# The combine stage of a mixture of experts: rounds of four tiles in a loop, or written out with TensorE sums

**Profiler page.** How to read it: one execution, slowest core, us unless ns; L and a number is a source line. 1 busy time by engine, 2 the same in 40 slices (tenths; PEclk the granted TensorE clock), 3 DMA queues, 4 the chain that set the end, 5 groups by cost and what they waited for, 6 DMA issues and landing times.

```text
span 664.0 us, 13743 instructions
## 1 busy us (share of the span) xinstructions
PE 540.0 (81%) x4771; PEld 396.0 (60%) x4772; DVE 367.8 (55%) x1107; ACT 312.6 (47%) x646; POOL 210.4 (32%) x439
## 2 busy tenths in 40 slices
PE   2577679999999999999999999888763399999700
PEld 1344546576566665675766666565652299999700
DVE  2443364675765768666758765646234244444375
ACT  1322635547556565565475565464210266666300
POOL 2111122232232331323343334243224334444432
PEclk9778698999999999999999999998565599999955
DMA  3899940529688697275384482454000111111041
GB/s 90 228 238 249 224 118 6 163 74 247 220 246 235 182 293 203 58 212 157 85 237 115 132 240 64 134 198 169 38 17 20 52 45 44 47 48 44 29 125 57
DMA packets 33989, 89.35 MB, mean 135 GB/s; under 512 B 6144, under 2 KB 19200, under 8 KB 33680
## 3 DMA queue, kind: packets, MB, share of 16 engines
q1 hardware_dynamic: 29776, 83.31, 44.8%
q0 software_dynamic: 2144, 4.41, 2.1%
q10 hardware_dynamic: 2016, 0.92, 0.5%
HBM read 74.91 MB, written 13.70 MB: 133 GB/s over the span
## 4 chain that ended last, share of the span: by engine, by line
PE 68%; DVE 12%; ACT 7%; issue 5%; POOL 4%; DMA 2%; SPq 1%; POOLq 0%; DVEq 0%; ACTq 0%
PE ps L529 13%; PE ps L514 11%; PE ps L749 10%; PE ps L522 7%; PE ps L756 5%; PE ps L538 3%; PE ps L650 2%; PE ps L710 2%; PE ps L725 2%; PE ps L587 1%; ACT PT L776 1%; DVE P L1079 1%; ACT c_qk L786 1%; PE ps L676 1%; PE ps L640 1%
## 5 line engine op out<-in xcount | busy, mean ns | idle before, releaser
L529 PE MATMUL ps<-big,PT 125*64 125x128 f32 x1536 | 103.0, 288 | 3.7 <-ACT w_d_qT L772 3.0
L420 POOL TENSOR_SCALAR vare<-mv 128x1 f32<-128x1 f32 x96 | 21.0, 218 | 261.0 <-DVE mv L913 261.0
L529 PEld LDWEIGHTS ps<-big,PT 125*64 125x64 f32 x1536 | 89.5, 144 | 18.4 <-issue 15.5
L776 ACT ACTIVATE PT<-ps 125x512 f32<-125x512 f32 x80 | 46.1, 596 | 56.4 <-PE ps L522 56.4
L522 PE MATMUL ps<-kc,P 128*125 128x128 f32 x384 | 63.6, 306 | 10.2 <-ACT P L812 7.6
L749 PE MATMUL ps<-big 128*128 128x128 f32 x560 | 70.3, 280 | 0.0
L749 PEld LDWEIGHTS ps<-big 128*128 128x128 f32 x560 | 67.4, 197 | 0.0
L522 PEld LDWEIGHTS ps<-kc,P 128*125 128x125 f32 x384 | 51.5, 203 | 19.2 <-ACT P L812 8.7
L422 POOL TENSOR_TENSOR rstd<-vare,minus_half 128x1 f32<-128x1 f32 x96 | 54.0, 563 | 8.0
L879 ACT ACTIVATE big<-big 128x512 f32 x70 | 40.1, 621 | 33.5 <-PE ps L749 32.9
L514 PE MATMUL ps<-big,w_b_xT 128*64 128x500 f32 x192 | 53.2, 635 | 0.0
(11 more groups left out here) (190 smaller groups left out, 987.1 us busy)
## 6 DMA issues: line engine op xcount, KB each, us to landing
big<-in_ctx_T SPq DMA_DIRECT2D x16, 1500.0 KB, 8.7
big<-in_ctx SPq DMA_DIRECT2D x16, 1344.0 KB
mbc<-mask_scaled SPq DMA_DIRECT2D x32, 375.0 KB, 5.8
routed<-zeros SPq DMA_DIRECT2D x4, 1935.0 KB, 18.6
big<-in_moe_T SPq DMA_DIRECT2D x2, 3072.0 KB, 11.1
big<-in_ctx SPq DMA_DIRECT2D x16, 156.0 KB
big<-routed SPq DMA_DIRECT2D x35, 64.5 KB, 1.8
big<-expert_out SPq DMA_DIRECT2D x16, 128.0 KB, 2.2
```

The lines of the kernel that those rows point to most:

```text
L529: m = nc.tensor.matmul(ps[HALF * b:HALF * (b + 1), 7, 0:128], PT[n][0:SP, c, HALF * b:HALF * (b + 1)], nat[i % U][0:SP, SC * b + c, :], st ...
L776: nc.scalar.activation(PT[n][0:SP, 4 * third:4 * third + 4, :].rearrange("p c t -> p (c t)"), ps[0:SP, bank, :], ACT.Identity).then_inc(s_ ...
```

**Timings so far.**

- median of 3 runs: 665.59 us (665.21 to 665.91)
- the profiled execution: 665.96 us, span 664.0 us
- PE, DVE, ACT, POOL busy: 81%, 55%, 47%, 32%
- the experts' matmuls end: 627.55 us into the span
- first gather issued; last tile scaled: 631.08 us; 658.24 us
- granted TensorE clock, 629 to 630, 630 to 631, 631 to 632: 1.00, 0.62, 0.50
- POOL, two operands of 128x128 f32 (L464, L472), mean: 479 ns, 431 ns
- POOL's last scatter of tokens ends; it next works at: 522.2 us; 534.21 us
- expert weights of 3.07 MB, issue to landing: 11.1 us

**Reference program.**

```python
x = layernorm(x + self_attention(x))
x = layernorm(x + cross_attention(x, ctx))
x = layernorm(x + linear(x))
x = layernorm(x + attention_1(x))
x = layernorm(x + cross_attention_1(x, ctx))
# L1_ffn: x is (32, 56, 128), 8 experts, top 2
weights = softmax of the two largest of x @ wg.T + bg
for e in range(8):
    g, u = x @ Wgate[e].T, x @ Wup[e].T
    out = out + (silu(g) * u) @ Wdown[e].T * weights[:, e:e + 1]
x = (x + out - mean) / sqrt(var + 1e-5)      # mean, var over the 128 channels
```

**Modification.** The loop of the combine stage is written out. SyncE issues four gathers of 3, 5, 5 and 3 tiles at once, into a buffer for all 16. GpSimd makes 32 diagonal matrices from the weights before its part of the experts' stage. TensorE sums a tile in PSUM with three matmuls: the identity with the token's row, and one diagonal with each of the two gathered rows. VectorE takes the moments from PSUM; GpSimd makes the roots and VectorE the shifts for a whole group; ScalarE scales from PSUM into the tile; SyncE stores a group with two transfers.

```diff
@@ -57,6 +57,8 @@
 LAST_LAG = 6
 STEPS = T + LAST_LAG
 
+BACK = ((0, 3), (3, 5), (8, 5), (13, 3))
+
 
 K_ID, K_HM, K_VM, K_TR, K_T8, K_LT, K_EB, K_B, K_TOK, K_PAD, K_PLACE, K_SPARE, K_END = (
     0, 128, 136, 138, 202, 266, 394, 402, 437, 438, 470, 502, 537)
@@ -198,6 +200,11 @@
         mv = sb("mv", [128, 6, 2])
         vare = sb("vare", [128, 6])
         rstd = sb("rstd", [128, 6])
+        last_st6 = sb("last_st6", [128, T, 6])
+        last_mv = sb("last_mv", [128, T, 2])
+        last_vare = sb("last_vare", [128, T])
+        last_rstd = sb("last_rstd", [128, T])
+        last_bias = sb("last_bias", [128, T])
         small = sb("small", [128, 2, 4])
         qbias = sb("qbias", [128, 1])
 
@@ -236,7 +243,8 @@
         xblkT = work(1056, 2 * 128).rearrange("p (n c) -> p n c", n=2)
         silu, hiddenT = (work(1312 + 1024 * n, 1024).rearrange("p (b h) -> p b h", b=2) for n in range(2))
         wblk = work(3360, 2048).rearrange("p (b w h) -> p b w h", b=2, w=2)
-        back, total = (work(6144 + 1024 * n, 1024).rearrange("p (n k c) -> p n k c", n=U, k=TOP) for n in range(2))
+        back = work(6144, T * TOP * C).rearrange("p (t k c) -> p t k c", t=T, k=TOP)
+        diagonals = [work(6144 + T * TOP * C, T * C).rearrange("p (t c) -> p t c", t=T), PT[0][:], PT[1][:, 0:T - SC, :]]
         ROUNDS_E = (NBLK + 1) // U
 
         block = ctx.enter_context(nc.Block())
@@ -271,12 +279,12 @@
         LN_OF = {L_A: 4, L_X0: 4, L_F: 4, L_N: 3, L_L: 3, L_X1: 4}
         rs = [sem(f"g_rs{n}") for n in range(6)]
         ga_xb, ga_o, gc_fb, gd_xb, gc_lw, gc_r2, gc_lb = sems("g", "xb o fb xbv lw r2 lb")
-        ln_st, ln_mv, ln_ve, ln_rs = sems("ln", "stats meanvar vareps rstd")
+        ln_st, ln_mv, ln_ve, ln_rs, ln_b = sems("ln", "stats meanvar vareps rstd bias")
 
         RS = group("r", "zero x2 xt xT lg pf dv scattered table")
         RN = 21
 
-        ES = group("e", "w1 xt xT g u si h dn ix y nu ex w c1 c2 x")
+        ES = group("e", "w1 xt xT g u si h dn ix y nu ex w dg c3 x")
         block_ld = [sem(f"block_loaded{n}") for n in range(U)]
         block_st = [sem(f"block_stored{n}") for n in range(U)]
         gathered = [sem(f"gathered{n}") for n in range(U)]
@@ -396,13 +404,16 @@
                 sp.wait_ge(block_st[n], 16 * len(range(n, NBLK, U)))
             sp.wait_ge(RS["zero"], Z_ALL)
 
-            def step_g(r, u):
-                i = U * r + u
-                wait(sp, ES["c2"], i - U + 1)
-                nc.sync.dma_start(back[:, u, :, :].rearrange("p k c -> p (k c)"),
-                                  expert_out[NBLK * BLK:, :].rearrange("(p t k) c -> p t (k c)", t=T, k=TOP)[:, bass.ds(i, 1), :]
-                                  .rearrange("p i c -> p (i c)")).then_inc(gathered[u], 16)
-            pipeline(sp, step_g, 0)
+            for g, (first, n) in enumerate(BACK):
+                nc.sync.dma_start(back[:, first:first + n].rearrange("p t k c -> p (t k c)"),
+                                  expert_out[NBLK * BLK:, :].rearrange("(p t k) c -> p (t k c)", t=T, k=TOP)[:, TOP * C * first:TOP * C * (first + n)]
+                                  ).then_inc(gathered[g], 16)
+            for first, n in BACK:
+                sp.wait_ge(ES["x"], first + n)
+                for b in range(2):
+                    nc.sync.dma_start(out.rearrange("(t b) n c -> b n t c", b=2)[b][:, first:first + n, :],
+                                      X[HALF * b:HALF * b + N, first:first + n, :]).then_inc(out_st, 16)
+            sp.wait_ge(out_st, 16 * 2 * len(BACK))
 
 
         @block.gpsimd
@@ -482,6 +493,12 @@
                 scatter(t)
 
 
+
+            pool.wait_ge(ES["w"], 3)
+            for d, k, first, n in ((0, 0, 0, T), (1, 1, 0, SC), (2, 1, SC, T - SC)):
+                nc.gpsimd.tensor_tensor(diagonals[d], ident.unsqueeze(1).to_broadcast([128, n, 128]),
+                                        weight[:, k, first:first + n].unsqueeze(2).to_broadcast([128, n, 128]), ALU.mult).then_inc(ES["dg"], 1)
+
             def step_e(r, u):
                 k, n = U * r + u - 3, (u - 3) % U
                 if live(k, NBLK):
@@ -493,13 +510,14 @@
                                                  ).then_inc(block_st[n], 16)
             pipeline(pool, step_e, 2, 2, ROUNDS_E)
 
-            def step_g(r, u):
-                i = U * r + u - 1
-                if live(i):
-                    pool.wait_ge(ln_ve, i + 1)
-                    v = (u - 1) % 2
-                    nc.gpsimd.tensor_tensor(rstd[:, v:v + 1], vare[:, v:v + 1], minus_half[:], ALU.pow).then_inc(ln_rs, 1)
-            pipeline(pool, step_g, 1)
+            def roots(g):
+                now = slice(BACK[g][0], sum(BACK[g]))
+                pool.wait_ge(ln_mv, sum(BACK[g]))
+                nc.gpsimd.tensor_scalar(last_vare[:, now].unsqueeze(2), last_mv[:, now, 1:2], EPS, None, ALU.add).then_inc(ln_ve, 1)
+                pool.wait_ge(ln_ve, g + 1)
+                nc.gpsimd.tensor_tensor(last_rstd[:, now], last_vare[:, now], minus_half[:].to_broadcast([128, BACK[g][1]]), ALU.pow).then_inc(ln_rs, 1)
+            for g in range(len(BACK)):
+                roots(g)
 
 
 
@@ -761,6 +779,24 @@
             pipeline(pe, step_e, 2, 2, ROUNDS_E)
 
 
+            def own_rows(i):
+                nc.tensor.matmul(ps[:, i % 8, 0:C], ident, tile(X, i), start=True, stop=False)
+
+            pe.wait_ge(ES["dg"], 3)
+            pe.wait_ge(ES["y"], NBLK)
+            for i in range(8):
+                own_rows(i)
+            for g, (first, n) in enumerate(BACK):
+                pe.wait_ge(gathered[g], 16)
+                for i in range(first, first + n):
+                    if i >= 8:
+                        pe.wait_ge(ES["x"], i - 7)
+                        own_rows(i)
+                    nc.tensor.matmul(ps[:, i % 8, 0:C], diagonals[0][:, i, :], back[:, i, 0, :], start=False, stop=False)
+                    second = diagonals[1][:, i, :] if i < SC else diagonals[2][:, i - SC, :]
+                    nc.tensor.matmul(ps[:, i % 8, 0:C], second, back[:, i, 1, :], start=False, stop=True).then_inc(ES["c3"], 1)
+
+
 
 
         @block.scalar
@@ -885,14 +921,14 @@
             pipeline(act, step_e, 1, 2, ROUNDS_E)
 
 
-            with act.Fori(0, T // 2) as i:
-                act.wait_ge(ES["x"], 2 * i + 2)
-                for b in range(2):
-                    nc.scalar.dma_start(out.rearrange("(t b) n c -> b n t c", b=2)[b][:, bass.ds(2 * i, 2), :],
-                                        X[HALF * b:HALF * b + N, bass.ds(2 * i, 2), :]).then_inc(out_st, 16)
-            act.wait_ge(out_st, 16 * T)
-
-
+            def norm(g):
+                act.wait_ge(ln_b, g + 1)
+                for i in range(BACK[g][0], sum(BACK[g])):
+                    nc.scalar.activation(tile(X, i), ps[:, i % 8, 0:C], ACT.Identity, bias=last_bias[:, i:i + 1], scale=last_rstd[:, i:i + 1]
+                                         ).then_inc(ES["x"], 1)
+
+            for g in range(len(BACK)):
+                norm(g)
 
 
         @block.vector
@@ -1173,42 +1209,27 @@
             pipeline(dve, step_e, 2, 2, ROUNDS_E)
 
 
-            def stats(v, src):
-
-                nc.vector.bn_stats(st6[:, v, :], src).then_inc(ln_st, 1)
-
-            def variance(v, n):
-
-                dve.wait_ge(ln_st, n)
-                nc.vector.memset(nudge[:, 0:1], 0.0)
-                nc.vector.bn_aggr(mv[:, v, :], st6[:, v, :]).then_inc(ln_mv, 1)
-                dve.wait_ge(ln_mv, n)
-                nc.vector.tensor_scalar(vare[:, v:v + 1], mv[:, v, 1:2], EPS, None, ALU.add).then_inc(ln_ve, 1)
-
-            def step_g(r, u):
-                i, j, l = (U * r + u - n for n in range(3))
-
-                def add(k, before_k):
-                    nc.vector.scalar_tensor_tensor(total[:, u, k, :], back[:, u, k, :], weight[:, k, bass.ds(i, 1)],
-                                                   before_k, ALU.mult, ALU.add).then_inc(ES[f"c{k + 1}"], 1)
+            def shift(g):
+
+                now = slice(BACK[g][0], sum(BACK[g]))
+                dve.wait_ge(ln_rs, g + 1)
+                nc.vector.scalar_tensor_tensor(last_bias[:, now].unsqueeze(2), last_mv[:, now, 0:1], -1.0, last_rstd[:, now].unsqueeze(2),
+                                               ALU.mult, ALU.mult).then_inc(ln_b, 1)
+
+            def moments(i):
                 if live(i):
-                    dve.wait_ge(gathered[u], 16 * (r + 1))
-                    dve.wait_ge(ES["w"], 3)
-                    wait(dve, ES["x"], i - U + 1)
-                    add(0, tile(X, i))
-                if live(j):
-                    dve.wait_ge(ES["c2"], j + 1)
-                    stats((u - 1) % 2, total[:, (u - 1) % U, 1, :])
-                if live(i):
-                    dve.wait_ge(ES["c1"], i + 1)
-                    add(1, total[:, u, 0, :])
-                if live(l):
-                    dve.wait_ge(ln_rs, l + 1)
```

(17 more changed lines are left out.)

**Estimate beforehand.** One loop through three engines was taken to bound the last 33 us. First gather landing at 634, groups scaled near 645, 648 and 650.5, plus 5.8 us of stores, gave 656.5 us span; predicted 658 us, range 654.5 to 661.5.

**Outcome.** The edit saved 1.2% of the run time.

The changed kernel took 657.07 us (median of 4 runs, 655.30 to 657.63) against 665.4 us (664.01 to 665.91): ratio 0.9879, 95% interval 0.9859 to 0.9899, or about 8 us less. The profiled run took 655.30 us, span 653.4 us.

A forecast was written before the change was run, and what follows sets the result against it.

The forecast's parts named there:

- one loop through three engines: Combine stage before, last 33 us: one loop through three engines binds it; sixteen tiles take 25 us, 1.56 us each.
- GpSimd's root of 577 ns: Combine stage before: GpSimd's root of 577 ns follows VectorE's moments tile by tile, on the path to the end.
- The 0.9 us of issue in each step of the chain: Combine stage before: some 0.9 us of each 1.56 us tile step is issue, on the path to the end.
- four roots in place of sixteen: Combine stage: making four of GpSimd's sixteen roots, each 577 ns, shortens the path to the end.
- taking both sums and the scaling off VectorE: Combine stage: moving both sums and the scaling off VectorE leaves it 463 ns per tile and shortens the path.
- The first gather: Start of the combine stage: three times as large, it takes 3 us instead of 2.13 us, landing at 634 us.
- the transfers don't bind: Combine stage: four gathers of 2.1 MB, at the expert weights' rate, land by near 640 us and don't bind.
- The clock: TensorE after waiting 4 us for the first gather: starts at half speed, 0.45 us per source matmul against 0.24 us.
- The hand-overs: Between groups, from tile 8 on: moments, root, shift and scaling cost 2.5 to 3.5 us per group.
- The tail: After the last scaling: the stores and the end take 5.8 us as before.
- The diagonals: GpSimd before its experts' part: 4,096 columns take some 14 us; first scatter 2 us late, absorbed by four buffers.
- The other side: Slower case, 0.05: gathers land together near 641 us, TensorE stays at half clock, experts start 4 us late; 668 us.

**Why the prediction was right, and where its steps were off.**

The forecast was 658 us with a range of 654.5 to 661.5; 657.07 us was measured, against 665.4 us before. Two lengths are used below: the *stage*, from the issue of the first gather of the combine stage to the end of the last scaling, and the *tail*, from there to the end of the span. Together they went from 32.9 to 25.8 us, 7.1 us less; the forecast had 7.5.

**The main cause.** Before, VectorE set the pace. A tile held it for 1.38 us in the rounds that were written out and for 1.49 us in the looped ones, with two weighted sums, statistics, moments, a variance and a scaling back to back. The change took away the loop and most of this list. With the loops written out and nothing else changed, every tile took 1.38 us, VectorE had no gap in it, GpSimd waited 0.75 us for it, and the stage took 25.7 us, down from 27.1. With the variance moved to GpSimd as well, and gathers, roots and stores by groups, but sums and scaling still on VectorE, a tile took 1.04 us and the stage 23.0 us. Of the 7.1 us, 5.0 were there in that kernel, which uses neither TensorE nor ScalarE for any of it: 1.4 us from the loop, 2.7 from VectorE's shorter list (4.3 us from its first instruction to its last, less 1.6 us for the larger first gather) and 0.9 in the tail. The other 2.1 us came with sums on TensorE and scaling on ScalarE. No run moved the variance alone.

**That one loop through three engines binds the stage.** This was the forecast's reading of the kernel before, and it was right only in VectorE's part. GpSimd's root of 577 ns was put on the path tile by tile. With the loops written out the way from variance over root, scaling and moments to the next variance was as long as VectorE's list, and held a scaling back by some 0.05 us (0.32 us behind the sum in place of 0.27); in the looped rounds it held nothing back, and behind them the last two scalings waited for it, 0.34 and 0.66 us. The 0.9 us of issue in each step of the chain was not lost: from 655.08 to 655.98 us, for one, VectorE was at work on a sum, a scaling, moments and a variance. And VectorE had six operations per tile, not five. The one left out of the count was the variance, an instruction of 0.15 us that cost 0.23 us of VectorE's 1.38 where it stood, right behind the moments that it waits for.

**That four roots in place of sixteen count.** The forecast put this on the path; it was wrong. With sixteen variances, roots, shifts and scalings, and the rest of the change as it is, the stage took 20.6 us in one trace, not more than the 21.3 us with four; the whole kernel took 658.89 us, not told apart from 657.07. One root in four cost 1.04 us on the mean, and each group waits for it as a whole.

**That taking both sums and the scaling off VectorE is worth what they cost there.** The direction was right, the worth small. Scaling on ScalarE, with the sums on VectorE, brought the stage from 23.0 to 22.8 us: VectorE then waited 4.0 us for roots to form the shifts, which it asked for one tile behind a group's end, against 1.8 us when it scaled and asked two tiles behind. Sums on TensorE brought it from 22.8 to 21.3 us. The kernel with the sums on VectorE took 656.30 us (654.27 to 659.74), not told apart from the change's 657.07 us. So once VectorE's list was down to about 1 us per tile, the way round the engines took over.

**The first gather.** It was put at 3 us; the chain has 3.70 us, a term undersized by 0.7 us. That the transfers don't bind was right: the last was put 9 us behind the first issue (3.07 MB in 11.1 us make 7.6 us of it), and all four had landed by about 635 us, some 7 us behind it, at 380 to 420 GB/s in the busiest stretches.

**The clock.** Right in kind: TensorE's last early matmul ended at 626.6 us, the clock fell to 1.2 GHz near 630 us, and the first gathered matmuls ran at 0.43 us each in place of 0.22. Twenty more matmuls in the gap held 2.4 GHz and made the way from the first gathered matmul to the last scaling 16.1 us in place of 17.6: the half clock costs 1.5 us. The Trainium skill ("TensorE: Matmul & The Clock Gate", section "HAM oscillation — how this bites in real kernels") describes this pattern, a burst of matmuls behind a wait for a DMA that starts at half clock; this trace agrees.

**The hand-overs.** The forecast had 2.5 to 3.5 us for each; from a group's variance to its last scaling the trace has 3.6 us (639.08 to about 642.7) and 3.6 us (644.13 to about 647.7) for the groups of five and 2.6 us (646.35 to 648.94) for the last. The root is part of it: it took 0.89 us for three columns and 1.20 us for five, where one tile's took 0.57. The larger miss is between the groups of five. Their scalings were put 3 us apart, at 645 and 648 us, and came 5.0 us apart, because 2.3 us of TensorE's matmuls stood in the way once more: the tiles could be summed only when the group ahead gave its slots of PSUM back. The last group came sooner than forecast, 1.2 us behind. With the gather, this made the stage 21.3 us where the forecast had 19.4.

**The tail.** It was taken as unchanged, 5.8 us, and was 4.5 us. The stores' queue isn't the reason, as with ScalarE issuing them again it was 3.5 us; the reason stays open.

**How the terms add up.** The stage was 1.9 us longer than forecast and the tail 1.3 us shorter. The forecast's stage and stores make 650.5 + 5.8 = 656.3 us of span, for which it wrote 656.5; its 25.4 us for both lengths stand against 25.8 us measured. That the two agree so well is in part luck: a stage too short and a tail too long cancelled.

**The diagonals.** 14 us of GpSimd was forecast, by scaling up instructions of 128 columns; three instructions took 7.4 us in all (3.6 us for the first, 3.8 us for the other two), and GpSimd then had nothing to do for 4.6 us. That they hide in the experts' stage was right: from the reciprocal of the experts' weights to the first gather it took 113.4 us, and 113.5 us before.

**The other side.** The forecast's strongest way to a slower kernel asked for gathers that land together near 641 us, a clock that stays low, and 4 us lost in the experts' stage. The first gather landed 3.7 us after its issue, the clock was back by 638 us, and the experts' stage lost nothing.

**What to carry to other kernels.**

Where one engine's instructions follow each other without a gap, its list is the price of a tile; take off first what waits for its predecessor, which can cost more than its own length (here a variance of 0.15 us right behind the moments, worth 0.23 us of a tile's 1.38). Look at the way round the other engines as well: here the way over the root was as long as the list to 0.05 us, so by these figures a shorter list alone would have met it at once (no run shows it). Count the gain only down to the next bound: in the change that was the way round four engines, and the two parts that moved most arithmetic, sums to TensorE and scaling to ScalarE, were worth 1.4 and 0.2 us of stage, with the waits for the roots where these kernels have them. Grouping small operations makes one operation cheaper per tile and the hand-over longer; where the next tiles need PSUM slots that the hand-over frees, one root per tile gave a stage no longer than one per group (20.6 and 21.3 us).

**What the hardware showed that was not expected.**

GpSimd's instructions with two operands were far cheaper by the column when they were long: an addition of 128 columns took 431 ns, a multiplication of 2,048 took 3.61 us (1.8 ns per column in place of 3.4). Its power of -0.5 was 0.57 us for one column, 0.89 for three and 1.20 for five. The Trainium skill ("GPSIMD Engine Reference", section "3.1 Elementwise — side-by-side cycle accounting") has 4497 ns for an addition of 2,048 float32 columns; the multiplication here, with broadcast operands, was shorter, and the measurement decides.

While these multiplications ran, an instruction of VectorE on a single column was held up. Timeline of the kernel after, these two lines of the source alone:

```profile
518.79 3.61 POOL L499 TENSOR_TENSOR big<-kc,weight 128x2048 f32<-128x2048 f32 x1
522.35 3.75 POOL L499 TENSOR_TENSOR PT<-kc,weight 128x1536 f32<-128x1536 f32 x2
523.06 3.06 DVE L1198 TENSOR_TENSOR place<-big,kc 128x1 int32<-128x1 f32 x1
526.25 0.14 DVE L1198 TENSOR_TENSOR place<-big,kc 128x1 int32<-128x1 f32 x1
```

It took 3.06 us in place of 0.14 and ended at 526.12 us, as GpSimd finished (526.10 us). By the Trainium skill ("SBUF — State Buffer", section "Who interferes with whom") an instruction of VectorE with two inputs in SBUF and one of GpSimd that reads SBUF exclude each other, and the second blocks until the first is done; this trace agrees. It cost nothing here, since the experts' first matmuls ran meanwhile.

Last, the place where the stage begins varied from 625.3 to 631.3 us between kernels whose code ahead of the experts' weights is the same. Between the profiles of before and after, 3.5 of the 10.6 us of difference in span come from there.
